# First sequence of a fused attention and FFN block: normalisation by feature groups, FFN1 copies between parts of the W2 addition

### What is the reference?

```python
# x: (8, 1024, 256); W1: (1024, 256); W2: (256, 1024); all float32
xn = (x - mean(x)) / sqrt(var(x) + 1e-5)
q = k = v = xn split into 16 heads of 16
attn = softmax(causal(q @ k.T / 4)) @ v
lt = xn[:, 1:17]; even = lt[:, ::2]; odd = lt[:, 1::2]
m1 = (even[:, :4, :, None] * odd[:, :4, None, :]).reshape(8, 1024, 256)
m2 = (even[:, 4:, :, None] * odd[:, 4:, None, :]).reshape(8, 256, 1024)
h = gelu(xn @ (W1 + scale * m1).T + b1)
out = x + attn + h @ (W2 + scale * m2).T + b2
```

### What does the change do?

The first sequence's normalisation works on groups of 128 features instead of 256: first group, tokens of half 0; first group, half 1; second group, half 0; and, behind VectorE's low parts of the first two turned tiles, second group, half 1. TensorE waits for the first group's semaphore for tiles 0 and 1 and for the last part for tiles 2 and 3. In the first burst, the copy of FFN1 tile 1 comes ahead of the W2 addition, this addition is made in two parts of half its columns with the copy of tile 2 between them, and the copy of tile 3 comes before W2's high part is cast.

```diff
-                pe.wait_ge(xn_half_ready if u == 0 else xn_ready, 1)
+                if u < 2:
+                    pe.wait_ge(xn_half_ready, u + 1)
+                else:
+                    pe.wait_ge(xn_ready, 1)
...
-            ln_apply(0, xn_half_ready)
-            ln_apply(1, xn_ready)
+            def first_apply(f, half, done):
+
+                for t in range(NT // 2 * half, NT // 2 * (half + 1)):
+                    part = xn[:, t, P * f:P * (f + 1)]
+                    ins = dve.tensor_scalar(part, part, mean_var[:, t, 0:1], rstd[:, t, :], ALU.subtract, ALU.mult)
+                if done is not None:
+                    ins.then_inc(done, 1)
+
+            first_apply(0, 0, xn_half_ready)
+            first_apply(0, 1, xn_half_ready)
+            first_apply(1, 0, None)
             for u in range(XT_USES):
+                if u == 2:
+                    first_apply(1, 1, xn_ready)
                 tok = slice(BANK * (u % 2), BANK * (u % 2 + 1))
                 dve.wait_ge(first_hi, u + 1)
...
-                add_m2(0, slice(0, 2))
                 copy_early(0, 0, 1, 2)
+                add_m2(0, slice(0, 1))
+                copy_early(0, 0, 2, 3)
+                add_m2(0, slice(1, 2))
+                copy_early(0, 0, 3, 4)
                 link(dve.tensor_copy(high, full))
-                for m in range(2, EARLY[0]):
-                    copy_early(0, 0, m, m + 1)
+                copy_early(0, 0, 4, EARLY[0])
                 split_gelu(0, 0, 0, half)
```

### What does the profiler show before the change?

The page is one execution under the profiler, slowest core; times in us unless marked ns, Lnnn a source line. Parts: engine busy times, 40 slices in busy tenths (PEclk is TensorE's granted clock), DMA queues, the critical chain, the costliest instruction groups (busy, mean ns, idle before and its releaser), DMA issues.

```text
span 856.5 us, 17751 instructions
## 1 busy us (share of the span) xinstructions
PE 807.8 (94%) x6952; PEld 426.9 (50%) x6952; DVE 661.8 (77%) x1364; ACT 688.5 (80%) x748; POOL 266.1 (31%) x533
## 2 busy tenths in 40 slices
PE   3898999999999999999999999999999999999996
PEld 2534545545455454554545554455555455554553
DVE  6997887969868798787887788786986969873353
ACT  3787888888888888888878888888888888888884
POOL 3224233232432324233241333323243232422321
PEclk9999999999999999999999999999999999999999
DMA  6987846666658755596646875666756775612202
GB/s 222 192 178 156 227 112 166 106 165 193 153 132 153 156 178 131 135 195 136 202 111 145 167 201 136 164 103 160 210 126 160 108 186 164 161 25 50 63 1 38
DMA packets 248306, 123.41 MB, mean 144 GB/s; under 512 B 198376, under 2 KB 215328, under 8 KB 247328
## 3 DMA queue, kind: packets, MB, share of 16 engines
q1 hardware_dynamic: 245744, 121.07, 59.8%
q10 hardware_dynamic: 2480, 1.22, 0.5%
HBM read 81.30 MB, written 40.95 MB: 143 GB/s over the span
## 4 chain that ended last, share of the span: by engine, by line
PE 63%; ACT 17%; DVE 14%; issue 4%; POOL 1%; DMA 0%; DVEq 0%
PE o_ps L579 23%; PE work L622 15%; PE scores L559 13%; PE work L600 11%; ACT probs L472 10%; DVE w L779 3%; ACT L472 2%; ACT gelu L492 2%; ACT gelu L487 2%; POOL probs L464 1%; DVE xt_pair L740 1%; ACT L487 1%; DVE xt_pair L741 1%; DVE gelu L844 1%; DVE o_sb L819 1%
## 5 line engine op out<-in xcount | busy, mean ns | idle before, releaser
L472 ACT ACTIVATE probs<-scores 128x1024 f32<-128x1024 f32 x576 | 555.0, 1024 | 107.7 <-PE scores L559 105.7
L464 POOL TENSOR_SCALAR_AFFINE_SELECT probs<-probs 128x256 f32<-128x256 f32 x512 | 258.9, 527 | 569.6 <-ACT probs L472 567.9
L579 PE MATMUL o_ps<-probs,v_ones 128*32 128x512 f32 (+3 forms) x3072 | 279.3, 490 | 2.5 <-DVE o_sb L819 1.6
L559 PE MATMUL scores<-q_stack,k_stack 64*128 64x512 f16 (+3 forms) x1536 | 186.5, 328 | 10.3 <-ACT probs L472 9.9
L579 PEld LDWEIGHTS o_ps<-probs,v_ones 128*32 128x32 f32 x3072 | 83.2, 109 | 133.3 <-issue 118.0
L559 PEld LDWEIGHTS scores<-q_stack,k_stack 64*128 64x128 f16 x1536 | 55.3, 94 | 173.1 <-ACT probs L472 123.2
L600 PE MATMUL work<-xt_hi,w_hi 128*128 128x512 f32 x256 | 107.1, 418 | 15.3 <-DVE gelu L844 10.0
L819 DVE STREAM_TRANSPOSE o_sb<-o_ps 128x512 f32<-128x512 f32 x64 | 45.8, 716 | 93.3 <-PE o_ps L579 93.0
L622 PE MATMUL work<-g_hi,w_hi 64*128 64x512 f32 x512 | 109.7, 423 | 0.0
L622 PE MATMUL work<-g_hi,w_lo 64*128 64x512 f32 x512 | 106.7, 412 | 0.0
L622 PE MATMUL work<-g_lo,w_hi 64*128 64x512 f32 x512 | 105.0, 405 | 0.0
(11 more groups left out here) (70 smaller groups left out, 612.5 us busy)
## 6 DMA issues: line engine op xcount, KB each, us to landing
q_dram<-xt_pair SPq DMA_DIRECT2D x31, 512.0 KB, 5.1
q_stack<-q_dram SPq DMA_DIRECT2D x62, 256.0 KB, 4.1
k_stack<-k_dram SPq DMA_DIRECT2D x124, 128.0 KB, 4.1
w<-w1t SPq DMA_DIRECT2D x8, 1024.0 KB, 8.1
xt_w<-w2t SPq DMA_DIRECT2D x8, 1024.0 KB, 6.7
k_dram<-xt_pair SPq DMA_DIRECT2D x16, 512.0 KB, 3.2
acc<-x SPq DMA_DIRECT2D x32, 256.0 KB, 6.3
out<-acc SPq DMA_DIRECT2D x126, 64.0 KB, 2.4
```

What stands on the lines that cost most here:

```text
L464: pool.affine_select(out=blk, in_=blk, compare_op=ALU.is_ge, fill=0.0, base=0, pattern=[[0, 2], [1, P]], channel_multiplier=-1).then_inc(m ...
L472: act.activation(probs[:, slot % RING, 2 * half:2 * half + 2, :].rearrange("p h q -> p (h q)"), scores[:, half, :], ACT.Exp, scale=EXP_SCA ...
L559: last = pe.matmul(scores[:, half, h * BANK + at:h * BANK + at + n], k_stack[rows, g % 2, half, kb * P:(kb + 1) * P], q_stack[rows, g % 2, ...
L579: last = pe.matmul(o_ps[VW * j:VW * (j + 1), half, q0 % BANK:q0 % BANK + n], v_ones[:, kb, heads_of(g).start + 2 * j, :], probs[:, slot % ...
```

### How long did it take before?

| what | before |
|---|---|
| median of 3 runs | 858.03 us (858.02 to 858.69) |
| profiled execution, its own time | 858.2 us |
| its span in the profile | 856.5 us |
| TensorE busy | 807.8 us (94%) |
| VectorE busy | 661.8 us (77%) |
| ScalarE busy | 688.5 us (80%) |
| GpSimd busy | 266.1 us (31%) |
| mean granted TensorE clock | 0.998 |
| chain that ended last | PE 63%, ACT 17%, DVE 14%, issue 4% |

### What was expected?

The prediction took a chain of waits carried mainly by VectorE to bound the first 40 us. Normalisation 1.7 us plus W2 addition 1.1 us gave 2.8, so 858.0 + 2.8 = 860.8 us, range 858.8 to 862.4.

### What happened to the run time?

About level: a run takes 0.33% more time than it did.

| what | before | after |
|---|---|---|
| median, 6 runs each, same comparison | 858.13 us (857.93 to 858.81) | 861.08 us (860.91 to 861.25) |
| ratio after / before | | 1.0033, 95% interval 1.002 to 1.0046 |
| span of the profiled execution | 856.5 us | 859.3 us |
| TensorE / VectorE busy | 807.8 / 661.8 us | 809.1 / 663.8 us |
| mean granted TensorE clock | 0.998 | 0.997 |

The kernel became slower by 2.95 us, and the profiled executions differ by 2.8 us. The timeline of the kernel after, around the normalisation, answers to the earlier trace rows. Its columns are start us, us, engine, line, operation, tiles, and the idle time before with what ended it.

What follows compares the result with a forecast made beforehand.

Steps and rivals of the forecast that it cites:

- The path: First 40 us: VectorE carries the chain, still at 65 us, so a delay there moves everything behind it.
- The normalisation: Last four operations queue behind VectorE's low part of the second tile; third tile turned from about 16.0, plus 1.7 us.
- The earlier first tiles: First tokens' group ready about 0.5 us earlier, the second about 1.0 us; this only lengthens waits.
- The W2 addition: First burst: halved addition plus 1.25 us, copies save 0.42 us idle; splitting GELU results begins about 1.1 us later.
- The small starts: Counted within the about 1.1 us by which splitting the GELU results begins later; no size of their own given.
- The sum: Whole kernel: 1.7 + 1.1 = 2.8 us slower, from 858.0 to 860.8 us.
- The other side: Earlier copies remove TensorE's 2.4 us bank wait, normalisation costs about 1 us: about 857.0; faster by over 0.2%: 0.05.

### Why was the prediction right, and where its terms were off?

The main cause of the measured 2.95 us is the place of the last part of the normalisation. It is queued on VectorE behind the low part of the second turned tile, and TensorE needs it for the third tile. TensorE idles 2.68 us there and starts the third tile 2.24 us later than before; the first 65 us are a chain through VectorE, so this goes to the end. With the same narrow operations but the last part placed at once behind the third, the stretch from the first normalisation to TensorE's steady work (55.51 us before) grew by 0.69 us instead of 2.48, so 1.79 us are the place's alone. The times agree. Each of the two kernels has a lower and an upper group of runs; the median of the lower ones is 858.71 us with the part placed at once and 860.43 with the change's placement, that of the upper ones 859.62 and 861.55. The medians of all runs, 859.58 and 860.97 us, differ by less because seven of ten runs of the first are in the upper group and three of six of the second.

- **The path.** Said: VectorE carries the chain until about 65 us and a delay before it moves everything. Right. Its hand-over to TensorE moved by 2.96 us, the span by 2.8, the median by 2.95.
- **The normalisation, forecast 1.7 us.** Direction and mechanism right, too small: with this part of the change alone the stretch grew by 2.48 us and the kernel took 860.97 us against 858.26. The mis-sized term is the 128-wide operation, put at 0.20 us and measured at 3.17 / 12 = 0.264. With 0.33 us for 256 columns the guess leaves only 0.07 us that doesn't depend on the width. Measured, 256 columns take 0.334 us and 128 take 0.264, so 128 columns cost only 0.07 us and about 0.19 us is paid for each operation whatever its width. Twelve operations then ended at 13.7 us, the low part of the second tile at 15.2 instead of 15.0, VectorE began the last four 0.15 us after it and not at once, and they took 1.1 us and not 0.8; the third tile was turned from 16.54 and not from 16.0.
- **The earlier first tiles.** Said: the first two come 0.5 and 1.0 us earlier and only lengthen waits. The second half is right: ScalarE's second tile came 0.64 us earlier and its next one 2.29 us later. The gains themselves were about half of what was said, again by the price of the narrow operation: counted from the first normalisation, TensorE began the first tile 0.26 us earlier, and VectorE's low part of the second began 0.53 us earlier.
- **The W2 addition, forecast 1.1 us.** Direction right, too large: with this part alone the stretch grew by 0.49 us. The addition grew by 1.04 us with this part alone and by 0.88 in the full change, and not by 1.25, because a 64-wide operation takes 0.25 to 0.26 us on the mean and not 0.27. The moved copies gave back slightly more than the 0.42 us of wait that was counted: with the copies moved and the addition whole the stretch shrank by 0.48 us, and the kernel took 857.68 us. Part of that is the addition itself, 2.97 us instead of 3.12: it started later and overlapped less with GpSimd's work, beside which its operations are slower (the last section has the numbers). The small starts that were added to the forecast on top of this did not appear.
- **The sum.** 1.7 + 1.1 = 2.8 was near the measured 2.95, but by two errors that nearly cancel, 0.8 too little and 0.6 too much. The direction and the carrier were reasoned rightly; that the sum came this close is luck. The parts add: 2.48 + 0.49 = 2.97 of the 3.07 us that the stretch grew with both. The rest, 0.10 us, is no more than one trace of each kernel can tell. A slower spread of the rows may hold it: it took TensorE 3.62 us with both parts, where VectorE waited 0.32 us for it, and 2.56 with the normalisation alone, and VectorE's first W1 addition came 14.48 us after the first normalisation against 14.31. The two kernels are the same program up to there, so this differs by execution and not by the change.
- **The other side.** Said: TensorE's 2.4 us wait for banks could vanish and bring the time down. It split into two waits of 1.8 us in all and a new one of 1.0 us for ScalarE's GELU, because the banks of the later tiles are freed only after VectorE has split the first ones (ScalarE's GELU of the fifth tile waited 1.13 us for it), and it had more to do before that.

### What carries over to other kernels?

Before an operation is cut, take its price from two widths of the same operation in the trace, not from half the duration: here a cut of 256 columns into two of 128 took 0.53 us instead of 0.33. Where an engine works its program in order, ask of a part that is moved back which engine waits for its semaphore, and what stands ahead of it that itself waits on others. A copy that frees a buffer may stand ahead of a long operation only if the engine had idle time to fill; cutting the long operation to make room can cost more than that idle time (here 0.88 to 1.04 us against 0.42).

### What did the runs show of the hardware?

- A VectorE normalisation with two per-partition operands starts 0.324 us after the one before at 256 columns and 0.256 us at 128 (starts in the traces before and after; the means above also hold the tail of the last of a group). That is about 0.19 us plus 0.53 ns per column. The Trainium skill, "Vector Engine (DVE) Microarchitecture Reference", section 5.2, puts the fixed part after queue overlap at about 75 ns for built-in operations; the rows here show more than twice that for this one, and the measurement decides. The slope agrees with the two elements a cycle that "VectorE: DVE Perf Modes" of the Trainium skill gives for this kind of operation on float32 in its perf-mode tier table.
- VectorE's additions to W1 and W2 were slower while GpSimd was at its selects. In all six traces the first few operations of the W2 addition ran beside them. At 128 columns these took 0.39 to 0.43 us from start to start and the others 0.35; at 64 columns, with the W2 part alone, 0.35 to 0.36 and the others 0.235. In the full change the two that overlapped took 0.23 and 0.30 us, and later ones of 128 columns beside GpSimd 0.34 to 0.41, so not each one is slower. The pairs of W1, 256 columns wide, started 0.55 us apart beside GpSimd and 0.39 to 0.46 without. These are starts in the traces; that GpSimd is the cause was not tested by a run.
- The W2 addition, which reads one input with a stride of four words, takes about 0.235, 0.35 and 0.59 us from start to start at 64, 128 and 256 columns where GpSimd is idle: 1.8 to 1.9 ns per column. The W1 addition, the same operation on adjacent words, takes 0.40 us at 256 columns. The same section 5.2 of the Trainium skill's microarchitecture page says that a port is at full rate only on runs of two or more adjacent words; the rows agree with it, while no run here changed the stride alone.
- The eight matmuls of 512 columns that spread the rows took 634 ns each after. In the other traces they fall from 634 to 379 ns on the way: the eight took 2.52 us before and 2.56 with the normalisation alone, against 3.62. At 634 ns they start 0.43 us apart, so 512 columns in 0.43 us, the 1.2 GHz level; at 379 ns they start 0.22 us apart, the 2.4 GHz level. The trace's record of the granted clock begins just where they change: at 17.26 us before, 18.50 with the copies moved and the addition whole, 19.48 with the normalisation alone, and 22.07 after, behind the last of them. Ahead of its first entry the views print 1.00, and the mean granted clock of the tables counts that stretch as full speed, so there the spacing of the matmuls is the witness. The idle 2.68 us of TensorE does not set the moment by itself, since it was the same in the last two of these kernels. "TensorE: Matmul & The Clock Gate" of the Trainium skill, part 1, says that the moment of the rise differs from run to run in the same kernel; these rows fit that: the first two of the four kernels are the same program up to there, and so are the last two, and their moments differ by 1.24 and 2.59 us.
- The kernel with the normalisation alone and the one with its last part moved have two groups of runs about 1.1 and 0.9 us apart, and 4 of the 29 runs of the kernel before lie apart from the rest as well, at 859.1 to 859.7 us. The upper groups have the lower mean granted clock, 0.995 to 0.997 against 0.998 to 0.999 in the lower groups of the first two kernels, but some runs of the kernel before at 858.2 us have 0.996 too. The cause is open: only executions of the lower groups were profiled.
